# A recommender tower on one core: one fold issued ahead of nine gathers, and the row stores moved by one chunk

**Trace summary.** One profiled execution on the slowest core, in us unless ns is written; L12 is line 12 of the kernel. 1 busy time (PEld: TensorE's weight loads), 2 busy tenths in 40 slices (PEclk: granted clock), 3 DMA queues, 4 the chain that ended last, 5 costly groups with the idle time before them and its releaser, 6 DMA issues.

```text
span 1291.1 us, 24212 instructions
## 1 busy us (share of the span) xinstructions
PE 1242.8 (96%) x6963; PEld 1026.3 (79%) x6963; DVE 1006.2 (78%) x2968; ACT 946.5 (73%) x3076; POOL 939.5 (73%) x978
## 2 busy tenths in 40 slices
PE   2598999999999999999999999999999999999998
PEld 1477888888878888888887888888888888888877
DVE  2088999958997689967899588976899678885873
ACT  3076888858887688867888578875888678885873
POOL 7777899957998588966889578985889445552471
PEclk9689999999999999999999999999999999999999
DMA  6146666655665467636656556654666356654350
GB/s 241 33 104 129 122 139 140 128 100 104 148 131 118 84 137 153 137 75 122 143 119 128 108 106 143 135 117 84 140 148 136 74 117 146 129 127 104 70 108 2
DMA packets 107425, 152.73 MB, mean 118 GB/s; under 512 B 57640, under 2 KB 63024, under 8 KB 107036
## 3 DMA queue, kind: packets, MB, share of 16 engines
q0 software_dynamic: 28128, 85.16, 35.8%
q1 hardware_dynamic: 78852, 65.55, 19.1%
q10 hardware_dynamic: 312, 0.48, 0.1%
HBM read 10.22 MB, written 0.00 MB: 8 GB/s over the span
## 4 chain that ended last, share of the span: by engine, by line
PE 89%; POOL 6%; issue 2%; DVE 1%; DMA 1%; ACT 0%; DVEq 0%
PE part L828 22%; PE part L832 21%; PE part L829 21%; POOL gathered L364 6%; PE ps_top L871 5%; PE ps_x L806 4%; PE ps_x L803 4%; PE ps_x L804 4%; PE part L838 2%; PE ps_top L883 1%; PE ps_top L934 1%; PE ps_misc L789 1%; DVE terms L704 1%; DMA terms<-terms 1%; PE ps_top L884 0%
## 5 line engine op out<-in xcount | busy, mean ns | idle before, releaser
L532 ACT ACTIVATE terms<-part,x_t 128x128 f32<-128x128 f32 x2560 | 695.3, 385 | 243.6 <-PE part L832 235.7
L704 DVE SCALAR_TENSOR_TENSOR terms<-part,x_t,terms 128x128 f32<-128x128 f32 x2304 | 634.6, 341 | 169.8 <-PE part L832 166.5
L828 PE MATMUL part<-w_hi,x_hi 128*128 128x512 f32 (+1 forms) x1280 | 510.8, 399 | 5.1 <-ACT terms L532 2.9
L832 PE MATMUL part<-w_hi,x_lo 128*128 128x512 f32 (+1 forms) x1280 | 498.4, 389 | 0.0
L829 PE MATMUL part<-w_lo,x_hi 128*128 128x512 f32 (+1 forms) x1280 | 497.7, 389 | 0.0
L364 POOL DMA_INDIRECT gathered<-in_tbl,ids x312 | 362.6, 1162 | 74.7 <-issue 67.2
L828 PEld LDWEIGHTS part<-w_hi,x_hi 128*128 128x128 f32 x1280 | 241.2, 188 | 67.3 <-DVE terms L704 7.9
L832 PEld LDWEIGHTS part<-w_hi,x_lo 128*128 128x128 f32 x1280 | 241.1, 188 | 52.4 <-DVE x_lo L672 0.3
L829 PEld LDWEIGHTS part<-w_lo,x_hi 128*128 128x128 f32 x1280 | 242.2, 189 | 46.9
L385 POOL TENSOR_TENSOR terms<-terms 128x640 f32<-128x640 f32 x126 | 197.7, 1577 | 88.7 <-DVE prods L659 72.4
L667 DVE TENSOR_TENSOR prods_lo<-prods,prods_hi 117x512 fp32r<-117x512 f32 (+1 forms) x224 | 169.2, 755 | 2.5 <-ACT prods_hi L501 2.4
(11 more groups left out here) (86 smaller groups left out, 930.3 us busy)
## 6 DMA issues: line engine op xcount, KB each, us to landing
terms<-terms POOLq DMA_DIRECT2D x126, 640.0 KB, 6.0
x_shifted<-x SPq DMA_DIRECT2D x634, 78.0 KB
gathered<-in_tbl,ids POOLq DMA_INDIRECT x312, 2.3
x<-x SPq DMA_DIRECT2D x62, 78.0 KB
x<-gathered SPq DMA_DIRECT2D x273, 8.0 KB
pair_sums<-in_w SPq DMA_DIRECT2D x1, 2496.0 KB, 9.9
w<-in_w SPq DMA_DIRECT2D x1, 2496.0 KB
wt<-in_wt SPq DMA_DIRECT2D x1, 768.0 KB
```

The lines of the kernel that those rows point to most:

```text
L532: ins = act.activation(terms[p][q][:, unit(i), :], part[:, k * H:(k + 1) * H], ACT.Copy, scale=x0_t[n % 2][:, 2 * p + q, j:j + 1])
L704: dve.scalar_tensor_tensor(out=total, in0=part_of(n, p, c, q)[:, k * H:(k + 1) * H], scalar=x0_t[n % 2][:, 2 * p + q, j:j + 1], in1=bias1[ ...
L828: pe.matmul(out, hi, w1_hi[:, f, :], start=True, stop=False)
L832: pe.matmul(out, lo, w1_hi[:, f, :], start=False, stop=True).then_inc(s_part, 1)
```

**Timings so far.**

- median of three runs: 1295.28 us
- profiled execution: its own time, its span: 1292.95 us, 1291.1 us
- PE busy (share of the span): 1242.8 us (96%)
- DVE, ACT, POOL busy: 1006.2, 946.5, 939.5 us
- PE waits, whole span, two longest: 18.8 us for `w_hi` and 15.4 us for the first gathers, both in the first 60 us

**Task.**

```python
e = stack([tbl_f[ids[:, f]] for f in range(39)], axis=1)        # 1024 x 39 x 16
def layer(X0, Xi, W, b):                                        # W: 128 x (39*Fi)
    return einsum('hjk,bjd,bkd->bhd', W, X0, Xi) + b            # Fi = 39, 128, 128
X1 = layer(e, e, W0, b0); X2 = layer(e, X1, W1, b1); X3 = layer(e, X2, W2, b2)
z = concat([X1.sum(2), X2.sum(2), X3.sum(2), dense], axis=1)    # 1024 x 400
y = relu(relu(z @ W_top1 + b_top1) @ W_top2 + b_top2) @ W_top3
```

**Patch.** For block 0 the two folds of the first `terms` pair are issued between gathers 30 and 31 of group 1, instead of after gather 39. And every group's stores of gathered rows, five rows at a time in eight places, are put one chunk of SP's loads later: chunks 1 to 6 of the group's second block and 0 and 1 of its third, instead of 0 to 6 and 0.

```diff
-ROWS_AT = {(1 + i // 7, i % 7): range(5 * i, min(5 * i + 5, NF)) for i in range(8)}
+ROWS_AT = {(1 + (i + 1) // 7, (i + 1) % 7): range(5 * i, min(5 * i + 5, NF)) for i in range(8)}
...
                 else:
                     gather(1, FETCH[BLOCKS - 2], s_gathered[1])
+                    fold(n, 0)
                     fetch(n, slice(0, None))
-                    fold(n, 0)
                 spread_blocks(n)
```

**Forecast.** The prediction took PE, busy for 96% of the span, to set the time. A 2.9 us wait plus 1.6 us lost to a lower clock made 4.5 us: 1295.28 - 4.5, about 1290.8 us, range 1289.3 to 1293.6.

**After the run.** Run time stayed within half a per cent, up by 0.28%.

The changed kernel takes 1297.34 us (median of 16 runs, 1295.34 to 1301.4); timed beside it, the kernel before takes 1293.83 us (16 runs, 1291.08 to 1295.49). The ratio is 1.0028, 95% interval 1.002 to 1.0036: slower by about 3.5 us, where 4.5 us less had been forecast. The profiled execution has a span of 1295.5 us, 4.4 us more than before.

A forecast was written before the change was run, and what follows sets the result against it.

The forecast's parts named there:

- the hole at 116 us: Early block 1: PE stands still 2.91 us while ACT waits 3.30 us for the second fold; removing it gains 2.9 us.
- The clock part of it: Nine matmuls behind PE's wait, 116.41 to 120.16 us, take 3.75 us instead of 2.1 at a lower clock; 1.6 us gained.
- what made the hole: POOL runs nine more gathers from 93.75 us and issues the two folds only at 105.48 us, so ACT enters block 1 late.
- whatever moves on other engines without making one is free: Work moved on engines other than PE costs nothing unless it makes a hole in PE's timeline; no cost was counted.
- the later stores keep SP from blocking its loads: Putting the row stores later keeps SP from blocking its loads on the later gathers; no separate gain was counted.
- several loads already ahead of DVE: SP has several loads ahead of DVE, so moving the stores costs nothing in the other groups.
- The sum of -4.5 us: PE's removed wait of 2.9 us plus 1.6 us of lower clock, taken from 1295.28 us, gives about 1290.8 us.
- Whatever is taken out of its few holes should reach the end: PE is busy 96% of the span, so time taken from its holes should shorten the whole kernel; here 4.5 us.
- the other groups do not care: In groups other than the first, moving the stores costs nothing.
- The rival that was named: Gathers queue behind the folds' data, POOL's tree runs late, same hole at `add_five`: 1295 us; no change within 0.2% had 0.15.

**Why the prediction was wrong.**

**The main cause.** SyncE (SP), the queue that loads `x0_shifted` (the shifted copies of `x0` that VectorE multiplies), had no time left in the first group of samples. There it issues 39 row stores between the loads, at 0.60 us a store and 0.74 us a load DMA at the median, and more beside a fold (the accumulating DMA that halves a buffer of terms); from the first store to the end of the copy for the next group's first block that is 57 us without a rest. Before the change, the last load of block 3 was issued by 167.3 us for a product at 171.05 us, with about 2 us to spare, and the one ahead of it had some 0.4 us. The earlier fold brought these products forward by about 5 us (the last to about 165.9 us, as the run with fewer stores shows), and the later stores put the last load back to 169.4 us, beside two folds of 640 KB each that were issued at 167.9 us. VectorE waited 9.3 us for three loads, TensorE 7.2 us for VectorE, and twelve matmuls behind the last wait ran at a lower clock. In all 10.4 us went where 5.1 had been won. With 23 of the 39 stores left out of the changed kernel, the waits were gone and it took 1287.85 us, 9.5 us less than with them. The kernel before, with the same 23 stores left out, took 1289.1 us: without these stores the two edits gain about 1.2 us (the intervals overlap), with them they lose 3.5. The loss hangs on these stores.

**Right: the hole at 116 us.** The prediction said that the fold issued at 94 us would free ScalarE and with it 4.5 us of TensorE. It was issued at 93.1 us, ScalarE no longer waited for it, and TensorE was 5.2 us ahead at block 2, of which 0.4 us were already there at block 1. The clock part of it was right too: the granted clock from 115 to 120 us was 0.67 before and 1.00 after.

**Right in size, in part for another reason: what made the hole.** The prediction put the whole hole down to the nine gathers ahead of the folds. With the stores alone put later, the folds were issued as late as before (105.58 us against 105.48), but ScalarE's wait for the second fell from 3.30 to 1.88 us and TensorE's from 2.91 to 1.49. In all likelihood row stores that ran beside the first folds held them up; their part was not measured by itself. With only the 23 stores taken from the kernel before, TensorE's wait was 1.13 us, but there the folds were also issued 1.9 us earlier, before the first store, so that run does not settle it.

**Wrong: "whatever moves on other engines without making one is free", and that the later stores keep SP from blocking its loads.** This is the step that failed: the prediction put the cost of the moved stores at nothing, and SP's queue was never costed. It took "several loads already ahead of DVE" for a reserve, where the stores were using that reserve up, and it missed that SP stands idle (from 109.5 to 112.1 us) while it waits for a product ahead of the first store. The stores then begin at 114.8 us, where they began at 106.8 before and at 109.9 with the fold alone moved; in that last run SP did not wait for the gathers at all, so there was no blocking for the later stores to avoid. The sum of -4.5 us lacked a term of +10.4, the time lost between the turns of blocks 3 and 4 (the points where TensorE transposes their `x0`).

**Wrong: "Whatever is taken out of its few holes should reach the end".** The sum was made for the fold alone, and its gain does not reach the end either. With only the fold moved the kernel took what it took before (ratio 0.9998): 4.8 us won, 5.3 us lost, to the same kind of late load. With only the stores moved it was 0.40% slower. The stores are the harmful half, and the other half has no room to show its gain.

**Right: that the other groups do not care.** From the turn of block 4 to the last one the difference to the kernel before went from +5.3 to +4.5 us, and with the fold moved and the first group's stores put early, it made no difference that could be measured whether the other groups' stores were in their old places or one chunk later (1299.7 and 1298.75 us, with overlapping intervals). Probably that is because a later group's second block is longer: it carries the last layers of the group before, and the turns of its blocks 2 and 3 lie 45.1 us apart in the kernel before (264.37 and 309.47 us), where the first group's lie 33.9 us apart.

**The rival that was named did not come.** It had the gathers queue behind the folds' data and ScalarE held up at `add_five`, the first add behind a fold. The nine gathers ended at 107.6 us, 2.1 us later than before, the tree's first add began at 108.4 us, and ScalarE met no wait there. The change came out slower by a way that was not on the list.

**What stays open.** That a load lands late because a fold is under way was seen in several traces (about 5 us in the changed kernel, 4.5 to 6.9 us in five others, 1.65 us without), but not measured by itself, so how the loss divides between late issue and slow landing is open. That 23 stores fewer also means 184 KB less to move was not separated from their issue time; with all 39 stores kept but issued three at a time, VectorE's waits up to 190 us fell from 8.8 to 4.4 us, which speaks for the issue time. Stores issued from another queue were not tried. With a sixth buffer for `x0_shifted` the kernel was 0.38% slower, and 5 us of it were lost in later groups for a reason not followed up. An order of the stores that keeps the whole gain with all of them in place was not found: with the first group's stores early and three at a time the gain lasted until 190 us and was lost to a store that stood right ahead of a copy.

**What to carry to other kernels.**

Before moving work on a queue that is "off the path", add up its issue time over the stretch and compare it with the pace of the engine that it feeds; a queue that issues without a rest is a second limit, even if no wait shows it yet. A gain on the path brings forward every deadline behind it, so look for the waits that were avoided by less than the gain. And where the order is free, try a small load ahead of a big transfer: in six traces here loads issued beside or just behind a fold came late, though no run tested the order by itself.

**What the runs showed of the hardware.**

A DMA costs its issuing queue time by itself: 0.60 us for a store of 8 KB and 0.74 us for a load DMA of 78 KB at the median, and up to 2.5 and 3.0 us. In the first group five stores took 3.1 us in most places, and 6 to 8 us in several where a pair of folds had been issued 1 to 3 us before.

A load used 1.65 us after its issue when no fold was ahead of it was used 5.2, 6.8 and 6.9 us after it, and in three further runs 4.5, 4.5 and 6.6 us, when a fold had been issued within the last 1.2 us before the load's first DMA or beside it; in the changed kernel the DMA engines' share in that stretch was 1.05.

In the changed kernel TensorE's matmuls took 0.39 us each behind a wait of 2.48 us, and 0.63 us behind the wait of 3.95 us that followed; the granted clock was 0.55 on average from 175 to 180 us, so most of that stretch was at the lower of the two levels, 1.2 GHz.
